# Loading x in eight contiguous pieces of eight features in a pairwise interaction kernel

## What was changed

All of x now comes out of the same flat DRAM input as W. Each tile is loaded in four pieces of eight features, so that there are eight loads instead of three, and the host lays out the input such that each load reads one contiguous region. In that region a partition's eight features (2,048 bytes, or 2,304 with W in the first load) lie together. The stores, the steps of TensorE and the order of the products are as before.

```diff
-FIRST_LOAD = 8
+LOAD_CUTS = ((0, 8, 16, 24, 32), (0, 8, 16, 24, 32))
...
+def load_pieces(t):
+
+    cuts = LOAD_CUTS[min(t, len(LOAD_CUTS) - 1)]
+    return list(zip(cuts, cuts[1:]))
...
-    x_tiles = x.rearrange("(t p) f e -> t p f e", p=LANES)
+    def packed(t, start, end):
+
+        at = LANES * (0 if (t, start) == (0, 0) else 1 + t * F + start) * E
+        n = end - start + ((t, start) == (0, 0))
+        return W_x[at:at + LANES * n * E].rearrange("(p f e) -> p f e", p=LANES, e=E)
...
-    loads = [[(0, FIRST_LOAD), (FIRST_LOAD, F)] if t == 0 else [(0, F)] for t in range(TILES)]
+    loads = [load_pieces(t) for t in range(TILES)]
...
-            sp.dma_start(W_x_sb[:, 0:1 + FIRST_LOAD, :], W_x).then_inc(x_landed[0][0], 16)
+            start, end = loads[0][0]
+            sp.dma_start(W_x_sb[:, 0:1 + end, :], packed(0, start, end)).then_inc(x_landed[0][0], 16)
             for t in range(TILES):
                 for n, (start, end) in enumerate(loads[t]):
                     if (t, n) == (0, 0):
                         continue
-                    sp.dma_start(x_sb[t][:, start:end, :], x_tiles[t, :, start:end, :]).then_inc(x_landed[t][n], 16)
+                    sp.dma_start(x_sb[t][:, start:end, :], packed(t, start, end)).then_inc(x_landed[t][n], 16)
...
-    x = nc.dram_tensor("x", (rows, F, E), F32, kind="ExternalInput").ap()
-    W_x = nc.dram_tensor("W_x", (LANES, 1 + FIRST_LOAD, E), F32, kind="ExternalInput").ap()
+    W_x = nc.dram_tensor("W_x", (LANES * E + rows * F * E,), F32, kind="ExternalInput").ap()
```

More of the change, by code:

```diff
@@ L57, in pair_pieces, with pairwise_interaction_kernel @@
     return chunks
-def pairwise_interaction_kernel(nc: bass.Bass, x: bass.AP, W_x: bass.AP, out: bass.AP):
-    B, F, E = x.shape
+def pairwise_interaction_kernel(nc: bass.Bass, W_x: bass.AP, out: bass.AP):
+    B, _, E = out.shape
+    F = LOAD_CUTS[0][-1]
     PAIRS = F * (F - 1) // 2
@@ L70, in pairwise_interaction_kernel @@
     assert B % LANES == 0 and 2 * E == LANES and F % GROUP == 0 and TWOS * LANES == 512
-    x_tiles = x.rearrange("(t p) f e -> t p f e", p=LANES)
+    assert PAIRS == out.shape[1] and W_x.shape[0] == LANES * (1 + TILES * F) * E
+    def packed(t, start, end):
+        at = LANES * (0 if (t, start) == (0, 0) else 1 + t * F + start) * E
+        n = end - start + ((t, start) == (0, 0))
+        return W_x[at:at + LANES * n * E].rearrange("(p f e) -> p f e", p=LANES, e=E)
     out_tiles = out.rearrange("(t p) q e -> t p q e", p=LANES)
@@ L263, in build_program @@
 def build_program(nc, rows, F, E):
-    x = nc.dram_tensor("x", (rows, F, E), F32, kind="ExternalInput").ap()
-    W_x = nc.dram_tensor("W_x", (LANES, 1 + FIRST_LOAD, E), F32, kind="ExternalInput").ap()
+    W_x = nc.dram_tensor("W_x", (LANES * E + rows * F * E,), F32, kind="ExternalInput").ap()
     out = nc.dram_tensor("out", (rows, F * (F - 1) // 2, E), F32, kind="ExternalOutput").ap()
-    pairwise_interaction_kernel(nc, x, W_x, out)
+    pairwise_interaction_kernel(nc, W_x, out)
 def kernel(r_x, L0_rec_W):
@@ L283 @@
     for c in range(CORES):
-        own = np.ascontiguousarray(x[c * rows:(c + 1) * rows])
-        inputs.append({"x": own, "W_x": np.concatenate([W2, own[:LANES, :FIRST_LOAD]], axis=1)})
+        tiles = x[c * rows:(c + 1) * rows].reshape(rows // LANES, LANES, F, E)
+        parts = [tiles[t][:, start:end] for t in range(rows // LANES) for start, end in load_pieces(t)]
+        parts[0] = np.concatenate([W2, parts[0]], axis=1)
+        inputs.append({"W_x": np.concatenate([part.reshape(-1) for part in parts])})
     r = run_bass_kernel_spmd(nc, inputs, core_ids=list(range(CORES)))
```

## The computation

```python
def reference(r_x, L0_rec_W):            # x: (2048, 32, 64), W: (64, 64)
    i_idx, j_idx = jnp.triu_indices(32, k=1)
    xw = jnp.einsum('bfe,ed->bfd', x, W)
    return xw[:, i_idx, :] * x[:, j_idx, :]   # (2048, 496, 64)
```

## Where the time went without the edit

| | before |
|---|---|
| median of 3 runs | 105.13 us (105.0 to 105.64) |
| profiled execution, its own time | 105.4 us |
| span of its slowest core | 103.6 us (cores: 102.9 to 103.6) |
| DVE (VectorE) busy | 71.3 us (69%) |
| PE (TensorE) busy | 24.1 us (23%) |
| ACT (ScalarE) busy | 11.6 us (11%) |
| HBM read, written | 2.13 MB, 32.51 MB |
| mean DMA rate over the span | 335 GB/s |

### One profiled run, no edit

The page is one execution under the profiler, slowest core; times in us unless marked ns, Lnnn a source line. Parts: engine busy times, 40 slices in busy tenths (PEclk is TensorE's granted clock), DMA queues, the critical chain, the costliest instruction groups (busy, mean ns, idle before and its releaser), DMA issues.

```text
span 103.6 us, 522 instructions; the slowest of 8 cores (102.9 to 103.6 us)
## 1 busy us (share of the span) xinstructions
PE 24.1 (23%) x160; PEld 20.0 (19%) x160; DVE 71.3 (69%) x73; ACT 11.6 (11%) x29; POOL 0.7 (1%) x6
## 2 busy tenths in 40 slices
PE   0489999999900000000000000000000000000000
PEld 0267888888900000000000000000000000000000
DVE  0059999999999999999999999999990000000000
ACT  4134433444220000000000000000000000000000
POOL 2000000000000000000000000000000000000000
DMA  2999999999999999999999999899999981879894
GB/s 73 307 319 344 412 395 360 333 351 374 361 368 339 368 358 348 375 353 326 376 364 366 347 409 335 304 398 334 328 398 326 345 279 53 350 317 422 317 365 183
DMA packets 4178, 34.66 MB, mean 335 GB/s; under 512 B 464, under 2 KB 592, under 8 KB 3024
## 3 DMA queue, kind: packets, MB, share of 16 engines
q1 hardware_dynamic: 4176, 34.64, 93.4%
HBM read 2.13 MB, written 32.51 MB: 334 GB/s over the span
## 4 chain that ended last, share of the span: by engine, by line
DVE 59%; DMA 15%; SPq 0%; issue 0%; DVEq 0%
DVE products L257 59%; DMA out<-products 9%; DMA W_x_sb<-x 6%; SPq L143 0%; DVEq L91 0%
## 5 line engine op out<-in xcount | busy, mean ns | idle before, releaser
L257 DVE TENSOR_TENSOR products<-xw_sb,x_sb 128x64 f32<-128x64 f32 (+23 forms) x38 | 35.8, 1022 | 0.0
L257 DVE TENSOR_TENSOR products<-xw_sb,W_x_sb 128x896 f32<-128x896 f32 (+27 forms) x30 | 31.1, 1118 | 0.0
L190 PE MATMUL xw_ps<-W_x_sb,xT_sb 64*128 64x64 f32 x124 | 15.4, 424 | 0.0
L190 PEld LDWEIGHTS xw_ps<-W_x_sb,xT_sb 64*128 64x128 f32 x124 | 13.9, 324 | 2.6 <-issue 2.3
L257 DVE TENSOR_TENSOR products<-xw_first,W_x_sb 128x960 f32<-128x960 f32 (+3 forms) x5 | 4.6, 965 | 6.4 <-PE xw_first L190 5.3
L220 ACT COPY xw_sb<-xw_ps 128x256 f32<-128x256 f32 (+2 forms) x18 | 5.3, 346 | 9.6 <-PE xw_ps L190 9.6
L213 ACT COPY xT_sb<-xT_ps 128x512 f32<-128x512 f32 (+2 forms) x10 | 5.0, 501 | 7.3 <-PE xT_ps L176 7.3
L176 PE MATMUL xT_ps<-identity,W_x_sb 128*128 128x128 f32 x16 | 4.7, 434 | 4.1 <-DMA W_x_sb<-W_x 3.7
L176 PE MATMUL xT_ps<-identity,x_sb 128*128 128x128 f32 x16 | 4.5, 431 | 0.0
L176 PEld LDWEIGHTS xT_ps<-identity,W_x_sb 128*128 128x128 f32 x16 | 2.8, 213 | 4.6 <-issue 3.7
L176 PEld LDWEIGHTS xT_ps<-identity,x_sb 128*128 128x128 f32 x16 | 2.9, 216 | 0.5
## 6 DMA issues: line engine op xcount, KB each, us to landing
out<-products SPq DMA_DIRECT2D x8, 704.0 KB, 4.0
out<-products SPq DMA_DIRECT2D x2, 2112.0 KB, 14.1
out<-products SPq DMA_DIRECT2D x1, 4160.0 KB, 21.9
out<-products SPq DMA_DIRECT2D x1, 3200.0 KB, 23.3
out<-products SPq DMA_DIRECT2D x1, 2880.0 KB, 18.5
out<-products SPq DMA_DIRECT2D x1, 2368.0 KB, 13.6
out<-products SPq DMA_DIRECT2D x1, 2240.0 KB, 15.1
out<-products SPq DMA_DIRECT2D x1, 1568.0 KB, 10.4
```

The source lines that it names most:

```text
L190: done = nc.tensor.matmul(to, xT_sb[s % 2][rows, m, :], W_sb[rows, :], start=True, stop=True)
L257: last = nc.vector.tensor_tensor(products[:, place:place + n, :], one.to_broadcast([LANES, n, E]), x_sb[t][:, j:j + n, :], ALU.mult)
```

## Timing with the edit

Change in run time: +0.7%.

| | before | after |
|---|---|---|
| median, with the runs before repeated beside it | 105.40 us (105.0 to 106.17, 15 runs) | 106.21 us (105.63 to 107.05, 15 runs) |
| ratio | | 1.007, 95% interval 1.0047 to 1.0092 |
| profiled execution, its own time | 105.4 us | 105.83 us |
| span of its slowest core | 103.6 us | 104.0 us |
| DVE busy | 71.3 us | 71.4 us |

What follows compares the result with a forecast made beforehand. Stores through the DMA engines were taken as the bound. Faster loads (0.4 us) and earlier products (0.2 us at most), less 0.2 us for packets, gave about 0.3 us gained: 104.8 us, range 103.8 to 105.8 us.

Steps and rivals of the forecast that it cites:

- The likeliest class, within 1%: Whole kernel: time within 1% of before, chance 0.66; faster by over 1% had 0.20, slower by over 1% 0.14.
- What bounds the kernel: Whole kernel: stores bound it, 32.51 MB written against 2.13 MB read; DMA start, bytes, speed and idle spot set the end.
- The loads' speed: Loads behind the first: all 1.8 MB at the first load's rate, 307 GB/s against 289 at full share, save 0.4 us.
- The packets: Loads of x: more and smaller packets may take 0.2 us back.
- The earlier products: VectorE's idle 1.10 us until 7.03 us goes; products and second store come about 1.1 us earlier, worth 0.2 us at most.
- The issues on SyncE: SyncE's queue: five more issues of 0.43 us end at about 4.2 us, before the first store at 5.96 us; cost nothing.
- The idle spot near the end: DMA engines, 85 to 88 us: skew from 2 KB packets could lengthen this idle spot by another 1 us.
- strongest way to slower: Loads and late stores: 1 us more idle at 85 to 88 us plus 0.4 us for loads give 106.5 us.

## Looking back

### Why the prediction was wrong

The prediction was 104.8 us with a range of 103.8 to 105.8 us; the kernel took 106.21 us. The likeliest class, within 1%, was right; the sign and the range were not. Of the miss, 0.27 us lie in the starting point: the kernel before was put at 105.13 us by 3 runs and is at 105.40 us by 15.

**The main cause.** With the change the DMA engines read x more slowly, at a time when they have hardly any free time, and what they lose there the last store ends later. On the mean of the eight cores the first 14 us run at 268.5 GB/s instead of 291.0. That leaves 0.32 MB behind, worth 0.88 us at the stores' 357 GB/s, against a measured +0.74 us (ratio 1.007, 1.0047 to 1.0092). In ten traces, of kernels that differ in their loads, the time lost orders by this rate, from the kernel before up to one with its loads cut by partitions, at 218.6 GB/s and +3.06 us. Two parts of the change slow the reads, each without the other. The eight pieces alone, with x left in place in DRAM, took 106.13 us, ratio 1.0066. The contiguous regions alone, in three loads with packets as large as before, took 105.64 us, ratio 1.0045. Whether the pieces cost time by their number or by their smaller packets is not shown: contiguous regions read in three loads with packets of 2,048 bytes gave 1.0058, between the 1.0045 with large packets and the 1.007 of the whole change, and the three intervals overlap.

In packet time the read packets take 7.81 us of every engine instead of 7.12: +0.69 us. Of these, 0.36 us are size, since 896 packets of 84 ns take 4.70 us for an engine where 256 large ones took 4.34, and 0.33 us are longer waiting inside packets. This is a way of counting and not two causes shown apart. With gaps in x and packets of 1,024 bytes, the 0.86 us of added packet time are 0.81 us of size and hardly any waiting; with gaps and large packets, all of the 0.66 us is waiting. The waiting can be seen: on core 0, 16 packets of 2,048 bytes that started between 4.17 and 4.62 us took 0.75 to 1.01 us each, while others between them took 84 ns. Waits of this length occur in the kernel before too, but between 3.60 and 5.90 us the waiting comes to 1.33 us an engine on the mean of the cores after the change, and to 0.78 us before.

**What bounds the kernel (right).** The prediction said that the stores bound it and that the end is set by when the DMA engines begin, how many bytes they move, and how fast. After the change the DMA engines run at 357 GB/s from 14 to 41 us on core 0, where they ran at 358. VectorE's busy time is 71.4 us against 71.3, and on all cores it ends its last product between 77.4 and 78.6 us in both kernels, some 25 us ahead of the end. The Trainium skill, "DMA: Bandwidth & Descriptors", section Specifications, gives about 358 GB/s as what HBM allows one core; the 353 to 358 GB/s of core 0's long windows agree with it. The short stretch from 9.90 to 14.00 us lies above it, at 416 GB/s after and 410 before.

**The loads' speed (wrong: the step that failed).** The prediction took 307 GB/s for the rate that any load from one contiguous region would have, against 289 for the strided ones, and booked 0.4 us of gain for the rest of the reads. In its place about 0.5 us were lost: read from contiguous regions in three loads, with packets as large as before, the kernel took 105.64 us, ratio 1.0045 (1.0015 to 1.0074), and packets of 6,144 bytes took 427 instead of 366 ns. The 307 had no such load behind it. It is the 264 GB/s of core 0 from 1.60 to 3.60 us over the share of 0.86. That stretch moved 0.53 MB, of which only 0.29 MB are the first load; the rest is the strided load behind it. On the mean of the eight cores the same division gives 238.5 / 0.88 = 271 GB/s, and the stretch from 3.60 to 5.90 us, with the strided loads, gives 267 / 0.98 = 273. So the rows showed no layout that reads faster.

**The packets (right sign, size not settled).** "More and smaller packets may take 0.2 us back" came from no row. Beside the contiguous regions in three loads the whole change costs 0.25% more, or 0.26 us, and the intervals overlap; beside the kernel before, with x in place, cutting the loads costs 0.70 us. The undisturbed times of the smaller packets alone make 0.36 us. With gaps in x, large packets cost 1.0045, 2,048 bytes 1.0065 and 1,024 bytes 1.0092. The same section of "DMA: Bandwidth & Descriptors" in the Trainium skill names 512 bytes as the smallest transfer at line rate. Here packets well above that still differ a little: 309 ns for 8,192 bytes are 37.7 ns a KB (of 1,000 bytes), 84 ns for 2,048 are 41.0, and 46 ns for 1,024 are 44.9.

**The earlier products (wrong).** The features 8 to 15 were to land 2.5 us sooner and VectorE to run 1.1 us ahead. But by the kernel's store pieces VectorE's first product behind feature 7 runs over features 8 to 18 (704 elements) and the next one over 19 to 31 (832 elements), so it needs two of the new loads at once and the last of the tile right behind them. On the mean of the eight cores the first of these products starts at 6.97 us instead of 7.36 us, and then VectorE waits again. Its waits for the loads behind the first come to 1.29 us after and 1.22 us before (on core 0 alone 0.48 and 1.10 us), and the operations of 896 elements start at 11.29 us and 11.23 us. A piece of the load that lies first in the queue gains little when the reads as a whole are slower. The prediction held that a lead of VectorE would be worth at most 0.2 us; no lead came, so the runs do not test it.

**The issues on SyncE (right).** Five more issues of about 0.43 us end at 4.4 us, ahead of the first store at 6.3 us on the slowest core, and packets of 2,048 bytes from the flat input cost the same within the intervals in three loads (1.0058) and in eight (1.007).

**The idle spot near the end (no part in it).** The prediction's strongest way to slower had 0.4 us of slower loads and 1 us of a longer idle spot, where one long store must end before the next may go. Slower loads came, and cost more than that; the longer idle spot did not. From 77.7 to 92 us an engine is without a data packet for 1.4 us on the mean of the cores after the change, and for 2.1 us before (2.3 in a second profile). In the profiled execution, which was 0.4 us faster than the median after the change, this gives back most of the loss: the mean span of the cores is 103.5 us against 103.2.

**What stays open.** Why the layout of before reads best. Large packets lost 0.45% with each load in a contiguous region of one flat tensor, 0.45% with gaps of 1,024 bytes behind the rows, and 0.39% in one flat tensor with the old pitch of 8,192 bytes; the kernel before, taken again, gave 0.9999. So neither packet size nor pitch alone is the reason. In the last of these, four cores kept 295 to 297 GB/s in the first 14 us and four fell to 248 to 262, which points to where the cores' data lie against one another in DRAM, but no run moved the data of one core alone. The kernel before has some of this as well: 280 to 305 GB/s, by core. Nor is it shown why the two costs do not add: the pieces cost 0.66%, the flat input 0.45%, both together 0.7%. The number of loads with large packets was not isolated either, since cutting by rows slowed the reads in a way of its own.

### What to carry to other kernels

When DMA engines are the limit, reads are not free because something else hides them: price a load in engine time, by its packets' undisturbed times and by the rate that loads in the same phase reach, and expect the difference at the end of the kernel. Cutting a load so that its consumer may start sooner pays only if the pieces do land sooner and the consumer is on the path; here VectorE waited 1.22 us for the loads before and 1.29 us after. "Contiguous in DRAM" was no gain here, where a partition's run already had kilobytes: time a new placement of the input before building on it. And before a rate is carried over from a stretch of one core, count which transfers the stretch holds and look at the other cores.

### What the runs showed of the hardware

- **Busy is not moving.** The same stretch of core 0, 3.60 to 5.90 us, had a DMA share of 0.97 at 280 GB/s before and 1.05 at 186 GB/s after; the mean of the cores was 0.98 at 267 and 1.03 at 175.
- **Placement of small tiles.** The Trainium skill, "DMA: Bandwidth & Descriptors", section Latency and other measured facts, reports copies slowed by row pitches of 512 KiB and more, and advises a padded pitch or contiguous tiles. No run here has such a pitch. At the 8,192 bytes of this case neither remedy helped: padding to 9,216 bytes cost 0.45%, and contiguous regions cost 0.45%.
- **Loads cut by partitions were slow here.** Cut into parts of 32 and 48 partitions, the loads' packets of 8,192 bytes took 632 ns on the mean and 495 ns at the tenth percentile, against 394 and 309 ns for loads over all 128 partitions, and the kernel lost 2.9%. Those of 6,144 bytes, in parts of 32 partitions, hardly changed (390 against 366 ns), so it is not settled what made the larger ones slow. The last read packet ended at 12.5 us on the mean of the cores, against 10.4 us before. The load of one tile in three parts, by the DMA issues of core 4, each part counted from its own issue (on core 4 of the kernel before, the whole landed 8.5 us after its issue):

```profile
x_sb<-x SPq DMA_DIRECT2D x2, 384.0 KB, 7.9
...
x_sb<-x SPq DMA_DIRECT2D x1, 256.0 KB, 8.7
```
